# Orders, banks and rows of h shared anew in a graph network kernel on eight cores

## The chip, the cores and the metric

One Trainium2 chip, all eight cores, one launch. The metric is the device time of the slowest core in microseconds. TensorE is called PE here, VectorE DVE, ScalarE ACT and GpSimd POOL. Each runs its own instruction queue in order, and they meet only at semaphores.

## The reference

The input x has 64 batches of 128 tokens by 512 features, adj is a 128 by 128 matrix. Four layers follow each other, each as x = layernorm(x + layer(x)):

```
layer 0: features become nodes (512). Cosine similarity of the nodes' rows, mean over the 64 batches;
         each node keeps its 153 largest other nodes; the kept graph A is normalised by its column sums;
         out = An^T (x adj) + bias
layers 1 and 2: W = adj * adj (elementwise); out = einsum('bnf,nm->bmf', x, W) + bias
layer 3: z_l, z_g, v = x W_lang^T, x W_grav^T, x W_V^T; two kernels over the tokens, one of cosines (relu),
         one exp(-distance^2 / 2 sigma^2), both masked by adj without its diagonal, each row divided by its sum;
         K = gate * K_l + (1 - gate) * K_g; out = (K v) W_O^T
```

## The kernel before, in words

Every core computes the whole similarity (16 groups of 4 batches) and the graph; of the four layers each core does its own 8 batches, as two groups g = 0 and 1 of G = 4 rows b. All products of 32-bit values are made of 16-bit parts: a high part (cast by ACT), a low part (the remainder, by DVE or POOL) and three matmuls, hi*hi, hi*lo, lo*hi (`product3`, lines 477 to 479). A 512-column product of one row and one weight tile is therefore three matmuls.

The order of the work is written out by hand, once for each engine, as a list of calls. A semaphore counts each kind of step, and a step waits for the count at which its input is there. The index of a step in its count comes from an order list: `MIX_ORDER`, `SPLIT_ORDER`, `DEV_ORDER`, `TR_ORDER`, `WIDE_ORDER`. The accumulators are eight banks of PSUM, shared in turn by tables: `MIX_BANK`, `FIRST_MIX_BANK`, `WIDE_BANK`, `TR_BANK`, `M_BANK`.

The steps that the change and the prediction touch:

- End of the graph's search (DVE): `add_kept` (L1423) adds the last kept part, `judge` (L1455) writes `found`, PE counts it with `count_found` (L563), `gather` brings the count to an integer, and `repair` loads it into a register and branches over a full search that is needed only where rows were missed; then it signals `a_done`. PE's `degrees` (L588) waits for `a_done`; DVE turns the degrees into scale columns (`dcol`, L1564 to L1579), PE spreads them (`spread_degrees`, L596), DVE makes the graph's four tiles (`normalised_graph`, L1586), ACT casts each (L1141), and PE starts layer 0 with `spread_first` (L629, L630, L635).
- `product(2, d)` is the last of three weight products, W_V by W_O, in four tiles d of 12 matmuls; ACT makes its high part (`product_hi`, L991), DVE the low part (`m_rest`, L1541). `xw` is x by adj (split by ACT L1019, DVE L1547).
- A layer of a group: stage A is `spread` (layer 0), B and C are `mix` of layers 1 and 2, in one bank each row. DVE's `add_up` (L1618, L1623) takes a bank into t_sb with the row's sum and frees it (`mix_used`). ACT's `deviations` (L1100) squares it, DVE's `variance` (L1652), ACT's `root_of` (L1028, L1030) and DVE's refine (L1642 to L1657) give 1/std, which is multiplied into the next layer's weights: high by ACT (`weights_split`, L1046), low by DVE (`norm_weights`, L1672). The rows themselves are split by `sum_split` (ACT, L1040) and `sum_rest` (DVE L1637, POOL L2027, L2029). `shift` and `take_shift` carry the mean.
- After layer 2: `h_rows` normalises four rows of h, two on ACT (L1033), two on POOL (L2034). PE turns h (`turn_h`, L680, four transposes to each j), ACT and DVE split it (`ht_split` L1057, `ht_rest` L1677). Layer 3: `yt` (three to twelve matmuls), `u_product`, `grams`, the two kernels, `turn_k`, `kt_rest`, `ku`; their splits are `yt_split`, `u_split` (L1065) and `yt_rest`, `u_rest` (L1685).
- DVE's queue around group 0's h reads: last sum of layer 2, variance, `add_up(0,1,3)`, norm, then group 1's layer 0 statistics and weights, then `ht_rest(0,0)`. PE's reads: turn_h(0,0), turn_h(0,1), the shift and the four mixes of group 1's layer 1, turn_h(0,2), turn_h(0,3), the four yt(GRAV, 0, j).

## Time and profile before

| | |
|---|---|
| median of 3 runs | 308.86 us (308.4 to 309.04) |
| the profiled execution | 308.81 us |
| its span on the slowest core (core 6) | 307.1 us |
| spans of the eight cores | 303.5 to 307.1 us |
| busy of that span | PE 87%, DVE 76%, ACT 57%, POOL 46% |
| mean granted clock, cores | 0.967 to 0.986 |

The span runs from a core's first to its last instruction. A row of the timeline gives start and duration; an idle time in brackets names who ended it. Matmuls are pipelined, so a 512-column matmul is shown with 0.38 us at full clock while the next starts 0.22 us after it.

### The profile page before, as it was taken

The numbers are of one execution on the slowest core, as the hardware profiler recorded it, in microseconds if no ns is written. First come the engines' busy times: TensorE is split into PE (matmuls) and PEld (weight loads), VectorE is DVE, ScalarE is ACT, GpSimd is POOL, SyncE is SP. The second block draws the span as 40 slices with busy tenths as digits, with TensorE's granted clock in tenths as the row PEclk, the third lists the DMA queues.
The fourth block names the chain that finished last, engine by engine and source line by source line (L and its number), as shares of the span: only waits on it lengthen the run. The fifth ranks groups of instructions, "written<-read, shape, count | busy, mean of one in ns | idle before, by whom it ended". The sixth has DMA issues, their size and how long they took to land.

```text
span 307.1 us, 5717 instructions; the slowest of 8 cores (303.5 to 307.1 us)
## 1 busy us (share of the span) xinstructions
PE 268.3 (87%) x2076; PEld 176.5 (57%) x2076; DVE 234.6 (76%) x581; ACT 175.2 (57%) x372; POOL 141.6 (46%) x186
## 2 busy tenths in 40 slices
PE   0398999999999999999977999879699997899980
PEld 0266777777777789996644454335236563556430
DVE  0889999999999626999994958858826466665874
ACT  3557757766775874016972477697716434244273
POOL 2556776876687799415920742443100212101421
PEclk9999999999999999999998999997989997999995
DMA  7979544544550330052000000000000000000033
GB/s 236 313 216 333 213 139 159 226 164 143 175 221 11 139 139 2 2 205 74 0 3 1 0 2 0 0 3 0 1 0 2 0 2 0 0 2 0 2 130 145
DMA packets 7581, 26.14 MB, mean 85 GB/s; under 512 B 896, under 2 KB 1024, under 8 KB 5632
## 3 DMA queue, kind: packets, MB, share of 16 engines
q1 hardware_dynamic: 7552, 25.76, 24.1%
q8 instruction: 17, 0.28, 0.4%
q14 instruction: 12, 0.10, 0.1%
HBM read 23.66 MB, written 2.10 MB: 84 GB/s over the span
## 4 chain that ended last, share of the span: by engine, by line
PE 51%; DVE 32%; ACT 9%; issue 5%; DMA 2%; POOL 1%; DVEq 0%; POOLq 0%; ACTq 0%
PE bank L490 8%; PE bank L498 8%; PE bank L477 6%; PE bank L478 6%; PE bank L479 6%; PE bank L503 5%; PE bank L500 5%; DVE ws_hi L1362 4%; DVE ss L1259 3%; PE bank L501 2%; ACT t L1100 2%; DMA h_sb<-x_turned 2%; DVE arena L1685 2%; DVE ws_lo L1672 1%; DVE bound L1377 1%
## 5 line engine op out<-in xcount | busy, mean ns | idle before, releaser
L498 PE MATMUL bank<-arena 128*128 128x512 f16 (+3 forms) x256 | 70.4, 301 | 1.4 <-DVE arena L1289 1.4
L500 PE MATMUL bank<-arena 128*128 128x384 f16 (+1 forms) x192 | 52.6, 274 | 0.0
L503 PE MATMUL bank<-arena 128*128 128x384 f16 (+1 forms) x192 | 52.5, 274 | 0.0
L490 PE MATMUL bank<-ident,y_f 128*128 128x128 f32 x256 | 39.8, 280 | 12.5 <-POOL y_f L1934 12.5
L501 PE MATMUL bank<-arena 128*128 128x128 f16 x256 | 49.6, 220 | 0.0
L1289 DVE TENSOR_TENSOR arena<-bank,arena 128x512 f16<-128x512 f32 x64 | 42.5, 681 | 4.8 <-ACT arena L905 4.7
L1259 DVE TENSOR_REDUCE ss<-t_sb 128x8 f32<-128x1024 f32 x32 | 38.7, 1210 | 7.6 <-ACT t_sb L893 7.6
L905 ACT ACTIVATE arena<-bank 128x512 f16<-128x512 f32 x64 | 37.6, 589 | 4.7 <-PE bank L490 4.7
L490 PEld LDWEIGHTS bank<-ident,y_f 128*128 128x128 f32 x256 | 30.7, 145 | 13.2 <-issue 11.3
L477 PE MATMUL bank<-arena 128*128 128x512 f16 (+1 forms) x100 | 31.8, 334 | 4.2 <-DVE arena L1685 2.9
L501 PEld LDWEIGHTS bank<-arena 128*128 128x128 f16 x256 | 25.1, 98 | 12.7 <-issue 0.4
L478 PE MATMUL bank<-arena 128*128 128x512 f16 (+1 forms) x100 | 32.0, 335 | 0.0
L479 PE MATMUL bank<-arena 128*128 128x512 f16 (+1 forms) x100 | 31.8, 334 | 0.0
L1685 DVE SCALAR_TENSOR_TENSOR arena<-bank,arena 128x512 f16<-128x512 f32 x24 | 16.1, 686 | 17.5 <-ACT arena L1065 17.5
L498 PEld LDWEIGHTS bank<-arena 128*128 128x128 f16 x256 | 25.1, 98 | 4.5 <-ACT arena L905 1.2
L1065 ACT ACTIVATE arena<-bank 128x512 f16<-128x512 f32 x24 | 14.0, 591 | 20.0 <-PE bank L479 19.9
L1934 POOL TENSOR_TENSOR y_f<-h_sb,rs 128x512 f32<-128x512 f32 x16 | 16.2, 1039 | 14.0 <-DVE rs L1281 12.8
L503 PEld LDWEIGHTS bank<-arena 128*128 128x128 f16 x192 | 18.8, 98 | 5.0 <-issue 0.2
L500 PEld LDWEIGHTS bank<-arena 128*128 128x128 f16 x192 | 18.8, 98 | 4.7 <-issue 0.2
L899 ACT ACTIVATE rs<-ssm 128x16 f32<-128x16 f32 (+1 forms) x17 | 3.7, 215 | 26.1 <-DVE ssm L1268 26.1
L477 PEld LDWEIGHTS bank<-arena 128*128 128x128 f16 x100 | 9.9, 99 | 13.7 <-issue 5.9
L2021 POOL TENSOR_TENSOR pool_held<-ones 128x1 f32<-128x1 f32 x4 | 0.8, 193 | 33.9 <-DVE nmr L1657 33.9
(280 smaller groups left out, 683.9 us busy)
## 6 DMA issues: line engine op xcount, KB each, us to landing
o_sb<-x_turned SPq DMA_DIRECT2D x3, 1024.0 KB, 8.5
t<-x_turned SPq DMA_DIRECT2D x3, 1024.0 KB, 5.1
wg_both<-x_turned SPq DMA_DIRECT2D x3, 1024.0 KB, 4.7
wl_both<-x_turned SPq DMA_DIRECT2D x3, 1024.0 KB, 4.9
h_sb<-x_turned SPq DMA_DIRECT2D x3, 1024.0 KB, 5.2
arena<-x_own SPq DMA_DIRECT2D x2, 1024.0 KB, 6.6
h_sb<-x_turned SPq DMA_DIRECT2D x2, 512.0 KB, 6.0
o_sb<-L_gnn_W_grav SPq DMA_DIRECT2D x1, 1024.0 KB, 5.1
```

Source lines behind the costliest of these rows:

```text
L477: eng.matmul(dst, a_hi, b_hi, start=start, stop=False)
L478: eng.matmul(dst, a_hi, b_lo, start=False, stop=False)
L479: return eng.matmul(dst, a_lo, b_hi, start=False, stop=stop)
L490: last = eng.transpose(XT_BANK[n % len(XT_BANK)][:, c], xn_f[:, b, c], ident[:, :])
L498: last = eng.matmul(S_BANK[t][:, r], hi[:, c], hi[:, r], start=first, stop=False)
L500: eng.matmul(S_BANK[t][:, off], hi[:, c], lo[:, off], start=False, stop=False)
L501: last = eng.matmul(CROSS_BANK[t][:, c], hi[:, c], lo[:, c], start=first, stop=end)
L503: last = eng.matmul(S_BANK[t][:, off], lo[:, c], hi[:, off], start=False, stop=False)
L905: eng.activation(xn_part(q, HI, b), XT_BANK[n % len(XT_BANK)][:, :], ACT.Copy).then_inc(xnhi_done, 1)
L1259: eng.tensor_reduce(ss[:, half.start * T:half.stop * T], sqr[:, half, :].rearrange("p b (t m) -> p (b t) m", t=T), AX.X, ALU.add).then_inc ...
L1289: eng.tensor_tensor(xn_part(q, LO, b), XT_BANK[n % len(XT_BANK)][:, :], xn_part(q, HI, b), ALU.subtract).then_inc(xnlo_done, 1)
L1685: eng.scalar_tensor_tensor(out=dst, in0=WIDE(kind, g, j)[:, :], scalar=scale, in1=hi, op0=ALU.mult, op1=ALU.subtract).then_inc(wide_used, 1)
```

## The change

Each engine's written list is changed, and the tables that go with it:

- PE: three of the four e steps of product(2,1) go ahead of `count_found`; product(2,2) is cut anew around `degrees` and `spread_degrees`. turn_h(0,2) and yt(GRAV,0,0) go ahead of group 1's layer 1. yt(LANG,1,1) goes ahead of grams(GRAV,1).
- DVE: `repair` goes ahead of m_rest(0). xw_rest(0,0) and (0,1) go behind the scale columns, and m_rest(1) between graph tiles 0 and 1. Layer 1's sums of group 0 start before xw_rest(1,2) and (1,3); `norm_weights` is cut in two so that sums go between. `h_rows` for rows 2 and 3 is DVE's. ht_rest(0,j), ht_rest(1,0) and (1,1) and yt_rest come earlier.
- ACT: layer 1's deviations of group 0 go ahead of group 1's row 0; layer 2's root and h_rows(0) and ht_split(0,j) come earlier; ht_split(1,0) and (1,1) go ahead of rectify(0).
- POOL: loses `h_rows`, and its sum_rest(0,1,0) comes after group 0's layer 1.
- Banks: group 1's layer 1 uses banks 1, 2, 0, 1 and its layer 2 banks 1, 2, 5, 7 (before: 1 and 2 in turn for all), with the waits that this needs. `USED_ORDER` says in which order `add_up` frees banks, since it is no longer the order of `MIX_ORDER`.

```diff
...
         h_act = sem("h_act")
-        h_pool = sem("h_pool")
+        h_dve = sem("h_dve")
         pe_tr = sem("pe_tr")
...
         FIRST_MIX_BANK = [bank[1], bank[3], bank[4], bank[5]]
+        SECOND_MIX_BANK = [bank[1], bank[2], bank[0], bank[1]]
+        THIRD_MIX_BANK = [bank[1], bank[2], bank[5], bank[7]]
         WIDE_BANK = [bank[3], bank[4], bank[0]]
...
         def mix_bank(n):
-            banks = FIRST_MIX_BANK if n <= LAST_OF_FIRST else MIX_BANK
-            return banks[n % len(banks)]
+            stage, g, b = MIX_ORDER[n]
+            if n <= LAST_OF_FIRST:
+                return FIRST_MIX_BANK[n % len(FIRST_MIX_BANK)]
+            if stage in "BC":
+                return (SECOND_MIX_BANK if stage == "B" else THIRD_MIX_BANK)[b]
+            return MIX_BANK[n % len(MIX_BANK)]
...
-        SPLIT_ORDER = [row for row in MIX_ORDER if row[0] in "AB"]
+        SPLIT_ORDER = ([("A", 0, b) for b in ROWS] + [("B", 0, b) for b in ROWS] + [("A", 1, b) for b in ROWS]
+                       + [("B", 1, b) for b in ROWS])
         hi_on_pool = lambda row: row[0] == "B" and row[2] < 2
...
-        DEV_ORDER = MIX_ORDER
+        DEV_ORDER = ([("A", 0, b) for b in ROWS] + [("B", 0, b) for b in ROWS] + [("A", 1, 0), ("A", 1, 1)]
+                     + [("C", 0, b) for b in ROWS] + [("A", 1, 2), ("A", 1, 3)] + MIX_ORDER[mix_at("B", 1, 0):])
         dev_at = lambda layer, g, b: DEV_ORDER.index(("ABCK"[layer], g, b))
+
+
+        USED_ORDER = ([("A", 0, b) for b in ROWS] + [("B", 0, 0), ("A", 1, 0)] + [("B", 0, b) for b in range(1, G)]
+                      + MIX_ORDER[mix_at("A", 1, 1):])
+        used_at = lambda stage, g, b: USED_ORDER.index((stage, g, b))
...
                 if earlier:
-                    eng.wait_ge(mix_used, earlier[-1] + 1)
+                    eng.wait_ge(mix_used, used_at(*MIX_ORDER[earlier[-1]]) + 1)
...
                 mix_free(mix_at(stage, g, b))
+                if (layer, g, b) == (1, 1, 2):
+                    eng.wait_ge(prod_used, 3 * T)
+                if (layer, g) == (2, 1) and b >= 2:
+                    eng.wait_ge(tr_used, tr_at(f"H{b}", 0) + 1)
                 product3(MIX(stage, g, b)[:, :], ws_hi[:, g, b, :], ws_lo[:, g, b, :],
...
                 if j == 0:
+                    if g == 1:
+                        eng.wait_ge(mix_used, used_at("C", 1, 2) + 1)
                     eng.wait_ge(h_act, 2 * (g + 1))
-                    eng.wait_ge(h_pool, 2 * (g + 1))
+                    eng.wait_ge(h_dve, 2 * (g + 1))
                 n = tr_at(f"H{j}", g)
...
                     eng.wait_ge(tr_used, tr_at("H3", g) + 1)
+                    eng.wait_ge(mix_used, used_at("C", 1, 3) + 1)
                 else:
...
             xw(0, 2)
+            product(2, 1, triangle=False, some=range(3))
             count_found()
-            product(2, 1, triangle=False)
+            product(2, 1, triangle=False, some=range(3, T))
+            product(2, 2, triangle=False, some=range(1))
             degrees()
-            product(2, 2, triangle=False, some=range(2))
+            product(2, 2, triangle=False, some=range(1, 3))
             spread_degrees()
-            product(2, 2, triangle=False, some=range(2, T))
+            product(2, 2, triangle=False, some=range(3, T))
...
             turn_h(0, 1)
+            turn_h(0, 2)
+
+            eng.wait_ge(prod_lo, 2 * T)
+            yt(GRAV, 0, 0)
             shift(1, 1)
...
                 mix(1, 1, b)
-            turn_h(0, 2)
             turn_h(0, 3)
-
-            eng.wait_ge(prod_lo, 2 * T)
-            yt(GRAV, 0, 0)
             yt(GRAV, 0, 1)
-            eng.wait_ge(prod_used, 3 * T)
+            eng.wait_ge(mix_used, used_at("B", 1, 2) + 1)
             yt(GRAV, 0, 2)
...
             yt(LANG, 1, 0)
+            yt(LANG, 1, 1)
             grams(GRAV, 1)
             turn_k(0)
-            yt(LANG, 1, 1)
             yt(LANG, 1, 2)
...
                 assert not hi_on_pool(("AB"[layer], g, b))
-                eng.wait_ge(mix_used, mix_at("AB"[layer], g, b) + 1)
+                eng.wait_ge(mix_used, used_at("AB"[layer], g, b) + 1)
                 eng.activation(t_hi[g][:, b, :], t_sb[g][:, b, :], ACT.Copy).then_inc(thi_done, 1)
...
                 n = dev_at(layer, g, b)
-                eng.wait_ge(mix_used, mix_at("ABCK"[layer], g, b) + 1)
+                eng.wait_ge(mix_used, used_at("ABCK"[layer], g, b) + 1)
                 if n >= len(squares):
...
             xw_split(1, 3)
+            for b in ROWS:
+                deviations(1, 0, b)
+            root_of("ln1", 0)
+            sum_split(1, 0, 2)
+            weights_split(2, 0)
+            sum_split(1, 0, 3)
             deviations(0, 1, 0)
             sum_split(0, 1, 0)
-            for b in ROWS:
-                deviations(1, 0, b)
-            sum_split(1, 0, 2)
-            root_of("ln1", 0)
-            sum_split(1, 0, 3)
-            weights_split(2, 0)
             deviations(0, 1, 1)
             sum_split(0, 1, 1)
-            deviations(0, 1, 2)
-            sum_split(0, 1, 2)
             for b in ROWS:
...
             root_of("ln2", 0)
+            deviations(0, 1, 2)
+            h_rows(0)
+            sum_split(0, 1, 2)
             deviations(0, 1, 3)
-            h_rows(0)
+            ht_split(0, 0)
             root_of("ln0", 1)
+            ht_split(0, 1)
+            weights_split(1, 1)
             sum_split(0, 1, 3)
-            weights_split(1, 1)
-            ht_split(0, 0)
-            ht_split(0, 1)
             product_hi(2, 3, m_hi, M_SCALE)
+            ht_split(0, 2)
             deviations(1, 1, 0)
             deviations(1, 1, 1)
+            yt_split(GRAV, 0, 0)
             deviations(1, 1, 2)
-            ht_split(0, 2)
             deviations(1, 1, 3)
...
             root_of("ln1", 1)
+            yt_split(GRAV, 0, 1)
+            weights_split(2, 1)
             sum_split(1, 1, 3)
-            yt_split(GRAV, 0, 0)
-            weights_split(2, 1)
-            yt_split(GRAV, 0, 1)
             yt_split(GRAV, 0, 2)
...
             u_split(0, 2)
-            rectify(0)
             ht_split(1, 0)
             ht_split(1, 1)
+            rectify(0)
             u_split(0, 3)
...
             yt_split(LANG, 1, 0)
+            yt_split(LANG, 1, 1)
             copy_gram(GRAV, 1)
             turned_split(kt_hi[:, :], "K", 0, K_SCALE)
-            yt_split(LANG, 1, 1)
             yt_split(LANG, 1, 2)
...
+            repair()
             m_rest(0)
-            repair()
-            m_rest(1)
-            xw_rest(0, 0)
-            xw_rest(0, 1)
...
+            xw_rest(0, 0)
+            xw_rest(0, 1)
             eng.wait_ge(db_done, 1)
             normalised_graph(0)
+            m_rest(1)
             normalised_graph(1)
...
+            def h_rows(g):
+                eng.wait_ge(norm_ready, r_at("ln2", g) + 1)
+                eng.memset(held[:, 0:1], 0.0)
+                for b in (2, 3):
+                    eng.tensor_scalar(h_two[g][:, b, :], t_sb[g][:, b, :], rstd[:, g, 2, b:b + 1], nmr[:, g, 2, b:b + 1],
+                                      ALU.mult, ALU.add).then_inc(h_dve, 1)
+
             def take_shift(layer, g):
...
             def norm_weights(layer, g):
+                norm_of_weights(layer, g)
+                weights_rest(layer, g)
+
+            def norm_of_weights(layer, g):
...
                 shift_of(layer, g).then_inc(shift_ready, 1)
+
+            def weights_rest(layer, g):
+
                 s = adj_at(layer + 1, g)
...
             norm_weights(0, 0)
+            take_shift(1, 0)
+            add_up(1, 0, 0)
+            add_up(0, 1, 0)
+            for b in range(1, G):
+                add_up(1, 0, b)
             xw_rest(1, 2)
-            add_up(0, 1, 0)
             xw_rest(1, 3)
-            take_shift(1, 0)
-            for b in ROWS:
-                add_up(1, 0, b)
             variance(1, 0)
+            norm_of_weights(1, 0)
+            add_up(0, 1, 1)
+            weights_rest(1, 0)
             sum_rest(1, 0, 2)
-            norm_weights(1, 0)
+            add_up(0, 1, 2)
             sum_rest(1, 0, 3)
-            add_up(0, 1, 1)
-            add_up(0, 1, 2)
             take_shift(2, 0)
...
             variance(2, 0)
+            norm(2, 0)
+            h_rows(0)
             add_up(0, 1, 3)
-            norm(2, 0)
             variance(0, 1)
-            norm_weights(0, 1)
+            ht_rest(0, 0)
+            norm_of_weights(0, 1)
+            ht_rest(0, 1)
+            weights_rest(0, 1)
+            m_rest(3)
             sum_rest(0, 1, 3)
             take_shift(1, 1)
-            ht_rest(0, 0)
             add_up(1, 1, 0)
             add_up(1, 1, 1)
-            ht_rest(0, 1)
+            ht_rest(0, 2)
             add_up(1, 1, 2)
             add_up(1, 1, 3)
-            m_rest(3)
-            ht_rest(0, 2)
+            yt_rest(GRAV, 0, 0)
             variance(1, 1)
...
             sum_rest(1, 1, 2)
-            norm_weights(1, 1)
+            norm_of_weights(1, 1)
+            yt_rest(GRAV, 0, 1)
+            weights_rest(1, 1)
             sum_rest(1, 1, 3)
-            yt_rest(GRAV, 0, 0)
-            yt_rest(GRAV, 0, 1)
             yt_rest(GRAV, 0, 2)
...
             norm(2, 1)
+            h_rows(1)
             yt_rest(LANG, 0, 1)
...
             refine_lang(0)
+            ht_rest(1, 0)
+            ht_rest(1, 1)
             whole_gram(0)
             gravity_degrees(0)
-            ht_rest(1, 0)
-            ht_rest(1, 1)
             u_rest(0, 3)
...
             yt_rest(LANG, 1, 0)
+            yt_rest(LANG, 1, 1)
             half_distances(1)
             kt_rest(0)
-            yt_rest(LANG, 1, 1)
             yt_rest(LANG, 1, 2)
...
                 if hi_on_pool(row):
-                    eng.wait_ge(mix_used, mix_at(*row) + 1)
+                    eng.wait_ge(mix_used, used_at(*row) + 1)
                     eng.tensor_copy(t_hi[g][:, b, :], t_sb[g][:, b, :]).then_inc(thi_pool, 1)
...
                 eng.tensor_tensor(t_lo[g][:, b, :], t_sb[g][:, b, :], t_hi[g][:, b, :], ALU.subtract).then_inc(tlo_pool, 1)
-
-            def h_rows(g):
-                hold("ln2", g)
-                for b in (2, 3):
-                    eng.tensor_scalar(h_two[g][:, b, :], t_sb[g][:, b, :], rstd[:, g, 2, b:b + 1],
-                                      nmr[:, g, 2, b:b + 1], ALU.mult, ALU.add).then_inc(h_pool, 1)
...
                 sum_rest(0, 0, b)
-            sum_rest(0, 1, 0)
             sum_rest(1, 0, 0)
             sum_rest(1, 0, 1)
+            sum_rest(0, 1, 0)
             sum_rest(0, 1, 1)
             sum_rest(0, 1, 2)
-            h_rows(0)
             sum_rest(1, 1, 0)
             sum_rest(1, 1, 1)
-            h_rows(1)
             for g in range(NG):
```

## Rows read from the trace of the kernel before

**Rows 1.** Cores: span in us, mean granted TensorE clock.
```profile
core 5: 303.5 us, clock 0.986
core 6: 307.1 us, clock 0.967
core 7: 306.9 us, clock 0.973
```

**Rows 2.** Waits of PE, 125 to 308 us: us in total, times, longest.
```profile
PE bank L477 <- DVE arena L1685: 4.8, 4, 2.9
...
PE bank L477 <- DVE wg_both L1623: 1.2, 2, 0.9
```

**Rows 3.** Windows, core 6: length, busy PE, PEld, DVE, ACT, POOL, PEclk, DMA.
```profile
160.00:164.00 4.00, 4.00 (x12) 1.66 (x11) 1.59 (x5) 0.00 (x0) 0.00 (x0) 0.58 0.01 2
...
256.00:260.00 4.00, 4.00 (x13) 1.85 (x14) 2.53 (x4) 1.79 (x3) 0.00 (x0) 0.57 0.00 0
...
170.00:175.00 5.00, 4.62 (x32) 2.51 (x32) 4.83 (x7) 2.91 (x6) 4.52 (x4) 1.00 0.00 0
```

**Rows 4.** Chain of waits: start, us, what (one matmul step each).
```profile
163.39 0.43 PE bank L478
...
176.62 0.22 PE bank L478
```

**Rows 5.** Windows, core 5.
```profile
255.00:259.00 4.00, 4.00 (x22) 2.07 (x21) 3.19 (x5) 1.72 (x3) 0.00 (x0) 1.00 0.00 0
```

**Rows 6.** Timeline, core 5, degrees: start, us, engine, line, out<-in, count.
```profile
162.43 0.95 PE L588 MATMUL bank<-ones,ws_lo 128*128 128x1 f32 x8
```

**Rows 7.** Timeline, core 6, from degrees to spread_first.
```profile
164.03 0.97 PE L588 MATMUL bank<-ones,ws_lo 128*128 128x1 f32 x8
...
166.69 0.15 DVE L1564 TENSOR_SCALAR dcol<-bank 128x4 f32<-128x4 f32 x1
...
168.07 0.65 PE L596 MATMUL bank<-ident,dcol 128*128 128x128 f32 x4 [1.76 <-DVE dcol L1577]
...
168.84 2.72 DVE L1586 SCALAR_TENSOR_TENSOR arena<-o_sb,dcol,bank 128x512 f32<-128x512 f32 x4 [0.75 <-PE bank L596]
...
170.40 0.38 PE L629 MATMUL bank<-arena 128*128 128x512 f16 x1 [0.38 <-ACT arena L1141]
```

**Rows 8.** Timeline, core 6, GpSimd and VectorE at layer 1's statistics.
```profile
193.90 1.66 POOL L2029 TENSOR_TENSOR arena<-t_sb,arena 128x512 f16<-128x512 f32 x1
...
194.47 1.11 DVE L1642 TENSOR_TENSOR r_t<-r 128x4 f32<-128x4 f32 x1
```

**Rows 9.** Timeline, core 6, layer 2's norm to yt(GRAV,0,3), and the last output.
```profile
204.33 0.17 DVE L1652 TENSOR_SCALAR half_var<-dev_sum 128x4 f32<-128x4 f32 x1 [1.95 <-ACT below L1100]
...
205.87 1.50 ACT L1033 ACTIVATE arena<-t_sb,nmr,rstd 128x512 f32<-128x512 f32 x2
...
207.71 1.26 PE L680 MATMUL bank<-ident,arena 128*128 128x128 f32 x8 [2.04 <-POOL arena L2034]
...
211.31 0.74 DVE L1623 SCALAR_TENSOR_TENSOR wg_both<-bank,shifted,bias_row 128x512 f32<-128x512 f32 x1
...
221.36 0.38 PE L477 MATMUL bank<-arena 128*128 128x512 f16 x1 [2.91 <-DVE arena L1685]
...
301.47 0.54 DVE L1780 TENSOR_SCALAR t<-wg_both,rstd,nmr 128x512 f32<-128x512 f32 x1
```

**Rows 10.** Timeline, core 6, turn_h(1,2), grams(GRAV,1), copy_gram, ku(0,0).
```profile
255.32 1.46 PE L680 MATMUL bank<-ident,h_sb 128*128 128x128 f32 x8 [1.74 <-DVE wl_both L1677]
...
266.78 0.23 PE L477 MATMUL bank<-wl_both,arena 128*128 128x128 f16 x1 [0.97 <-DVE arena L1685]
...
269.67 0.60 ACT L1078 ACTIVATE arena<-bank 128x512 f32<-128x512 f32 x1 [3.22 <-PE bank L479]
...
273.16 0.38 PE L477 MATMUL bank<-arena 128*128 128x512 f16 x1
```

**Rows 11.** Timeline, core 7, degrees.
```profile
163.93 0.95 PE L588 MATMUL bank<-ones,ws_lo 128*128 128x1 f32 x8
```

**Rows 12.** Windows, core 7.
```profile
256.00:260.00 4.00, 4.00 (x14) 1.71 (x14) 2.33 (x4) 1.70 (x3) 0.00 (x0) 0.57 0.00 0
```

## The prediction

> **What bounds the kernel now.** The cores first [rows 1]: core 6 is the slowest with 307.1 us, core 7 needs 306.9, core 5 only 303.5, and the granted clock follows the same order. PE has most of the work, so it should be full, and is not. In the list of what PE waits for after 125 us [rows 2] a few lines are one event each: 2.9 us for yt's low part, and in the timeline 2.04 for the rows of h [rows 9] and 1.74 for ht_rest [rows 10]. The cores have these gaps in the same places and lengths, so they come from the written order. A second cost hangs on them. In four stretches of four microseconds core 6's granted clock is 0.57 or 0.58, which is 1.2 GHz for most of the stretch (the first and last of the four in [rows 3]), and each stands behind a gap of 1.7 to 2.9 us. A 512-column matmul step takes 0.43 us there and 0.22 at full clock [rows 4]: a stretch costs PE about 4 x (1 - 0.57) = 1.7 us. Core 5 has the same gaps and full clock in the last stretch [rows 5]: a gap does not bring low clock every time.
>
> The change touches three stages. I replay each engine's queue in its new order with durations from the rows. All times are on core 6's clock of before; what an earlier stage gives shifts all that follows and is added at the end.
>
> **Front, 157 to 171 us.** Before [rows 7]: xw(0,2) ends at 157.6, PE waits for `found` until 159.5, runs product(2,1) at low clock and starts degrees at 164.03. VectorE answers at 166.69, since m_rest(1) and two xw_rest stand ahead of it; then spread_degrees 168.07, graph tile 0 168.84, spread_first 170.40. The new order puts 9 of the 12 matmuls (9 x 0.216 = 1.9) into the first gap, so the count of `found` stays at 159.6. Six more (1.3) and the count (0.4) follow, and PE is at degrees by 161.3. It must then have a_done, which stands behind add_kept (ends 161.0) and a register load and a branch on VectorE, which have no rows. Bounds: not before 161.0; and core 5, whose search ended at the same time and whose clock was full, started degrees at 162.43 [rows 6] with m_rest(0) (0.6) still ahead of the branch. So degrees starts between 161.3 and 162.3; I take 161.7, near the low end, for core 5's PE had only just arrived. The dcol steps start 1.0 later (162.7) and take 168.07 - 166.69 = 1.4 (164.1); PE fills that with six matmuls. Two xw_rest (1.3) stand after them and ahead of tile 0: 165.4, and spread_first 1.56 later as before, 166.95. m_rest(1) (0.65), the low part put between tiles 0 and 1, ends at 166.7, in time for its bank, but makes tile 1's cast late by 0.4 for PE. Gain on core 6: 170.40 - 166.95 - 0.4 = 3.05. That m_rest(0) comes later costs nothing: its reader waits for counts that are there by 166.7.
>
> **Middle, 187 to 232 us.** VectorE now takes layer 1's shift right after the weights. add_up(1,0,0) ends 188.5, add_up(0,1,0) 189.15 (0.65 each), so mix(1,0,3) goes at 189.3 and spread(1,1) at 189.9 instead of 190.5. ScalarE's four deviations of layer 1 end at 192.05 instead of 193.3, since A's row no longer stands ahead, and GpSimd is then idle. Before, it was in an operation of 1.66 us while tiny VectorE steps took up to 1.11 us [rows 8] instead of 0.16; that 1 us goes. The statistics come at 193.7, ws_lo at 194.5, and PE, which ends the spreads at 195.1, no longer waits for them. The mixes of layer 2 end at 198.3 instead of 200.3, the last after sum_rest(1,0,3) at 197.5, and product(2,3) ends at 203.5. add_up of layer 2 starts at 197.75, its deviations end at 201.35 instead of 204.3, and from there to the rows of h it is 205.87 - 204.33 = 1.5 as before [rows 9]: 202.95. Two rows on ScalarE take 1.5 [rows 9], to 204.45. The other two, on VectorE instead of GpSimd, take 2 x 0.54, the price of the same form at the end [rows 9], and are done at 204.0. The turns start at 204.6 against 207.71: 3.1.
>
> Half of that is spent again. ScalarE carries sum_split, deviation, two ht_split, root, ws_hi (1.3), sum_split and product_hi in one line to 210.15; m_rest(3), sum_rest and take_shift follow on VectorE. mix(1,1,2) now needs m_rest(3) for bank 0 and goes at 210.95, and add_up(1,1,0) starts at 211.75, 0.4 later than before [rows 9]. But turn_h(0,2) and yt(GRAV,0,0) are done by then, and the big wait shrinks: ht_rest(0,2) ends 213.7, add_up(1,1,2) 214.35, yt_rest(0,0) 215.65, ht_rest(0,3) 217.15. So yt(GRAV,0,2), with its new wait, runs from 215.05 to 217.0, and yt(GRAV,0,3) starts at 217.25 instead of 221.36 [rows 9]: 4.1. The 24 matmuls from there take 5.2 at full clock; with no long gap ahead I drop the low clock of 222 to 226 (1.7). C's four banks instead of two drop the 0.9 that the third mix waited [rows 2]; the weights (220.4) and the last sum_rest (221.05) are there when PE comes at 222.45. grams(GRAV,0) starts 4.1 + 1.7 + 0.9 = 6.7 earlier. Group 1's h rows (1.1 us on VectorE at 239) lie in its idle time.
>
> VectorE's and GpSimd's overlap is a place where the change could hurt: rows 8 show small steps stretched from 0.16 to 1.11. From rows, a meeting of an h row with a GpSimd operation costs 0 to 1.66; GpSimd's neighbours end at 199.5 and start at 205 in my order, so I take 0.
> The Trainium skill, SBUF — State Buffer, section "Who interferes with whom", says that VectorE's two-port forms, tensor_scalar among them, and GpSimd lock each other out for a whole instruction, so that moving h rows to VectorE invites such a block. By that rule the sum would be one GpSimd operation longer if they met.
>
> **Late, 250 to 273 us.** turn_h(1,2) waited 1.74 us [rows 10] for ht_rest(1,0), behind whole_gram and gravity_degrees; low clock followed. Now ht_rest(1,0) and (1,1) end at 252.6 and 253.2, PE turns at 253.45, and two yt end at 256.65. spread_norm_column then waits for ht_rest(1,3) until 257.25, a new stall of 0.6. grams(GRAV,1) starts at 264.2 without a wait instead of 266.78 [rows 10], although yt(LANG,1,1) comes ahead of it. But ku(0,0) must have kt_rest, behind copy_gram and half_distances, 3.45 after the grams' end (269.7 to 273.16 [rows 10]). yt(LANG,1,1) no longer covers that: ku comes at 267.1 + 3.45 = 270.55 instead of 273.16, with a new gap of 1.2. Gain 2.6 on core 6, 1.7 of it clock; 1.0 on a core without the low stretch. From 273 on nothing changes.
>
> **The sum.** Core 6: 3.05 + 6.7 + 2.6 = 12.35, span 294.75. Core 7 started degrees at 163.93, at full clock like core 5 [rows 11], so its front gives 162.43 - 161.7 for the count plus the 0.6 behind it, 1.3; its last stretch was low too [rows 12]: 306.9 - 1.3 - 6.7 - 2.6 = 296.3, now the slowest. The profiled execution took 308.81 with a span of 307.1; 1.7 lies around it. 296.3 + 1.7 = 298.0; its 308.81 is the median 308.86 within 0.05. A measurement of this kernel can tell about 0.2% (0.6 us) from no change.
>
> **Rivals.**
> A. The clock takes part back. The new order leaves gaps of 1.5 (before spread_first), 1.45 (before turn_h(0,2)) and 1.2 (before ku). The rows show low clock behind 1.74 and more, and full clock after the 1.76 at 168.07 [rows 3, 7]. If two of the new gaps bring it on the path, 2 x 1.7 = 3.4: 301.4. For it: they lie near the mark. Against: all are shorter than any that did it.
> The Trainium skill, TensorE: Matmul & The Clock Gate, section "A second HAM failure mode: psum-queue depth-cycling", says that short idles between groups of matmuls can already make the clock swing; by that rule rival A holds, though no stretch of this trace shows it for gaps so short.
> B. The wait only moves. ScalarE is nearly full from 204.5 to 217. If its line runs 3 us slower than I lay it out, mix(1,1,2) and ht_split(0,3) are 3 late and PE waits there instead: 301. With A also, 304.
> C. The change does not do what it says in front: the branch, not m_rest(0), sets a_done, and core 7 gains nothing there: 298.0 + 1.3 = 299.3.
> D. Slower. PE now holds shift(1,1) and mix(1,1,*), group 1's layers, behind turn_h(0,2) and so behind group 0's h. Each microsecond by which ht_rest(0,0) is late reaches the end. It decides from 10.8 us after the planned 207.15, at 218; 12 late gives 310. It would take a wait in ScalarE's or VectorE's line that I misread: before, h was there at 207.6.
>
> **How the numbers follow.** Forecast (all three stages, 295.5 to 300) 0.58; A 0.13; B 0.15; C 0.07; A and B taking everything, no change, 0.03; D 0.04. Faster 0.93, same 0.03, slower 0.04. The low end: a_done at its early bound, the new stalls and one more low stretch gone, 298.0 - 0.4 - 1.8 - 1.0 = 294.8. The high end is B with A, 304.
>
> **What would show it.** Right: degrees within 2.5 us of the count; spread_first 3 us earlier on core 6; no PE gap over 1.7 after 157; turns of h near 201.5 (204.6 - 3.05); under 0.5 idle before yt(GRAV,0,3); no wait before turn_h(1,2) and one of about 1.2 before ku(0,0). Wrong: a gap of 2 us or more on PE between 200 and 220, or granted clock near 0.57 where PE is full.

## The result, and the profile after

The changed kernel takes 297.32 us (median of four runs, 297.24 to 297.42). The kernel before, run beside it, takes 308.86, so 11.5 us more; the ratio is 0.961, 95% interval 0.9584 to 0.9637. The prediction was 298.0, in a range of 294.8 to 304.0. Some executions, whatever the kernel, in which some cores show a lower clock for long, take several per cent longer; they, and cores 0 and 1 in e2_middle's profile, are left out of all times, ratios and tables here.

The profiled execution took 297.24 us. The first rows are the page's busy times and the shares of the chain that ended last:

```profile
PE 262.6 (89%) x2076; PEld 175.3 (59%) x2076; DVE 235.0 (80%) x587; ACT 174.8 (59%) x372; POOL 138.3 (47%) x180
...
PE 49%; DVE 34%; ACT 8%; issue 5%; DMA 2%; POOL 1%; DVEq 0%; POOLq 0%; ACTq 0%
```

The busy shares rose (PE from 87% to 89%, DVE from 76% to 80%) because the span is shorter; PE's busy time itself fell from 268.3 to 262.6 us and DVE's stayed (234.6 and 235.0). The view of the cores answers [rows 1]:

```profile
core 0: 295.5 us, clock 0.993
...
core 5: 294.1 us, clock 0.994
core 6: 293.7 us, clock 0.990
core 7: 295.1 us, clock 0.993
```

Core 6 was the slowest and is the fastest; no core's clock is under 0.990, where those three had 0.967 to 0.986. The list of PE's waits (core 0, from 125 us; total, times, longest) answers [rows 2]:

```profile
PE bank L642 <- ACT arena L1163: 1.5, 1, 1.5
PE bank L777 <- DVE wl_both L1713: 1.4, 1, 1.4
PE bank L699 <- DVE arena L1713: 1.3, 1, 1.3
PE bank L490 <- DVE arena L1713: 1.1, 1, 1.1
PE bank L490 <- DVE arena L1721: 0.9, 2, 0.6
```

The wait of 2.9 for yt's low part is gone, and no line holds a gap over 1.51. (L490 is the L477 of before, L699 the L680, L1713 the L1677.) PE's timeline on core 6, at the places that the prediction times, answers [rows 7, 9, 10]:

```profile
161.64 1.05 PE L601 MATMUL bank<-ones,ws_lo 128*128 128x1 f32 x8 [0.40 <-DVEq L1495]
...
166.94 0.38 PE L642 MATMUL bank<-arena 128*128 128x512 f16 x1 [1.50 <-ACT arena L1163]
...
200.96 1.09 PE L699 MATMUL bank<-ident,arena 128*128 128x128 f32 x8 [0.66 <-ACT arena L1055]
...
213.06 0.39 PE L490 MATMUL bank<-arena 128*128 128x512 f16 x1
...
220.97 0.22 PE L490 MATMUL bank<-arena 128*128 128x128 f16 x1
...
246.71 0.62 PE L777 MATMUL bank<-ident,rstd 128*128 128x128 f32 x4 [1.41 <-DVE wl_both L1713]
...
259.96 0.39 PE L490 MATMUL bank<-arena 128*128 128x512 f16 x1 [1.08 <-DVE arena L1713]
```

These are degrees, spread_first, the turn of h, yt(GRAV,0,3), grams(GRAV,0), spread_norm_column(0) and ku(0,0). The windows of core 6 answer [rows 3]: where they had a granted clock of 0.57 or 0.58, it is 1.00.

```profile
160.00:164.00 4.00, 3.60 (x20) 1.78 (x18) 2.71 (x14) 1.65 (x3) 0.00 (x0) 1.00 0.01 2
208.00:212.00 4.00, 3.55 (x19) 1.96 (x20) 3.69 (x11) 3.66 (x10) 3.47 (x4) 1.00 0.01 2
256.00:260.00 4.00, 2.92 (x23) 1.59 (x21) 2.77 (x5) 1.68 (x3) 0.00 (x0) 1.00 0.00 0
```

**A finer measure than the span.** The moment at which the graph's search ends (the count of `found`) differs by up to 2.5 us between the cores of one execution, in no fixed pattern, and the latest core sets the time. From there on the cores agree almost exactly. So the table splits PE's timeline at two rows: from the count's first matmul to the first of degrees (a), and from there to the end of the last matmul (b). For core 6 of the changed kernel these are 161.64 - 159.54 = 2.10 and 285.95 - 161.64 = 124.31.

| kernel | a, us | b, us, number of cores |
|---|---|---|
| before | 2.83 (2), 4.06 to 4.52 (6) | 131.80 (1), 133.3 to 133.4 (5), 135.1 (2) |
| e4_filled | 2.83 (8) | 131.7 to 131.8 (8) |
| changed | 2.10 to 2.12 (8) | 124.28 to 124.37 (8) |
| e1_front | 2.10 (8) | 131.0 to 131.2 (3), 132.7 (3), 134.4, 135.6 |
| e2_middle, cores 2 to 7 | 2.83 (5), 4.51 (1) | 125.43 (3), 127.13 (3) |
| e3_late | 2.83 (3), 4.20 to 4.52 (5) | 132.8 to 133.0 (8) |
| e5_low_first | 2.10 (8) | 124.29 to 124.34 (8) |
| e6_h_on_pool | 2.10 (8) | 124.29 to 124.33 (8) |
| e7_two_banks | 2.10 (8) | 125.94 to 125.98 (5), 127.65 (3) |
| e8_late | 2.10 (8) | 122.55 to 122.60 (8) |
| e9_all | 2.10 (8) | 122.01 to 122.10 (8) |
| e10_pe_order | 2.10 (8) | 126.1 to 127.3 (8) |
| e11_rows_later | 2.10 (8) | 124.60 to 124.70 (8) |
| e12_all_later | 2.10 (8) | 122.33 to 122.40 (6), 124.00 (2) |

Within a kernel the cores mostly stand in steps of about 1.7 us (1.65 to 1.7 in e2_middle, e7_two_banks and e12_all_later, 1.3 to 1.8 before and in e1_front): that is one low stretch of the clock on the path. A low stretch that PE's next waits can absorb does not show in b. e10_pe_order has no such steps and is taken up below.

### The profile page after: what moved, and what is told of

The parts are those of the page before. It is cut to its first block, busy times and chain, and to the rows that moved or that the text cites. A ratio compares the mean times of both kernels' runs of the same rounds, so it can differ in the third digit from the quotient of the medians.

```text
span 295.5 us, 5721 instructions; the slowest of 8 cores (293.7 to 295.5 us)
## 1 busy us (share of the span) xinstructions
PE 262.6 (89%) x2076; PEld 175.3 (59%) x2076; DVE 235.0 (80%) x587; ACT 174.8 (59%) x372; POOL 138.3 (47%) x180
## 4 chain that ended last, share of the span: by engine, by line
PE 49%; DVE 34%; ACT 8%; issue 5%; DMA 2%; POOL 1%; DVEq 0%; POOLq 0%; ACTq 0%
PE bank L503 8%; PE bank L511 8%; PE bank L490 6%; PE bank L516 6%; PE bank L513 5%; PE bank L492 5%; PE bank L491 5%; DVE ws_hi L1384 5%; DVE ss L1281 3%; DMA h_sb<-x_turned 2%; PE bank L514 2%; ACT t L1122 2%; DVE bound L1399 1%; DVE arena L1721 1%; DVE arena L1311 1%
## 5 line engine op out<-in xcount | busy, mean ns | idle before, releaser
L490 PE MATMUL bank<-arena 128*128 128x512 f16 (+1 forms) x100 | 31.1, 328 | 1.8 <-DVE arena L1713 1.1
L491 PE MATMUL bank<-arena 128*128 128x512 f16 (+1 forms) x100 | 31.2, 328 | 0.0
L492 PE MATMUL bank<-arena 128*128 128x512 f16 (+1 forms) x100 | 31.2, 328 | 0.0
L2077 POOL TENSOR_TENSOR arena<-arena,adj_off 128x512 f32<-128x512 f32 x2 | 2.5, 1270 | 40.7 <-ACT arena L1109 40.7
L490 PEld LDWEIGHTS bank<-arena 128*128 128x128 f16 x100 | 9.8, 98 | 10.6 <-DVE arena L1713 2.5
```

Source lines behind the costliest of these rows:

```text
L490: eng.matmul(dst, a_hi, b_hi, start=start, stop=False)
L491: eng.matmul(dst, a_hi, b_lo, start=False, stop=False)
L492: return eng.matmul(dst, a_lo, b_hi, start=False, stop=stop)
```

## The experiments

**Is the low clock a cost of its own?** The kernel before, with matmuls that nothing reads put into its five longest gaps. The order of all the rest is untouched.

```diff
+            def fill(dst, n):
+                for _ in range(n):
+                    eng.matmul(dst[:, :], wv_hi[:, 0, 0:P], wv_hi[:, 0, :], start=True, stop=True)
...
             yt(GRAV, 0, 2)
+            fill(bank[5], 12)
             yt(GRAV, 0, 3)
```

> The kernel before with five of PE's gaps filled by matmuls whose result nobody reads (8 before the count, 7 before spread_degrees, 8 before turn_h(0,0), 12 before yt(GRAV,0,3), 7 before turn_h(1,2), each 0.22 us, shorter in sum than the gap). It adds work and changes no order. Theory (low clock follows the gaps and costs 1.7 us in each stretch where PE is the bound, so 3.4 to 5 us of the change's gain is clock): granted clock full to the last gap, 305.2 us, ratio 0.988. Rival (the low stretches lie beside the path, all of the gain is order): 308.9. Second rival (low clock does not hang on the gaps): stretches stay at 0.57 and 308.9.

Measured: ratio 0.9894 (0.9857 to 0.9931), 3.3 us less. Each of the five filled gaps still ends with 0.2 to 0.4 us of waiting, so the fill delays nothing. Core 6, windows:

```profile
160.00:164.00 4.00, 4.00 (x24) 2.36 (x23) 2.39 (x7) 0.60 (x1) 0.00 (x0) 1.00 0.01 2
...
220.00:224.00 4.00, 4.00 (x20) 1.83 (x19) 1.50 (x3) 0.60 (x1) 0.00 (x0) 1.00 0.00 0
...
256.00:260.00 4.00, 4.00 (x20) 1.81 (x19) 2.81 (x6) 0.60 (x1) 0.00 (x0) 1.00 0.00 0
```

No window of any core shows a low clock, and all eight cores have b = 131.7. That is also the value of core 2 of before (131.80), whose one low stretch behind degrees, from 208 to 212, was absorbed by the waits behind it. So the clock holds 3.3 of the 11.5 us, and 8.2 must come from the order alone. Both rivals fall.

**The three stages alone.** e1_front: the kernel before with the new front of PE and VectorE.

```diff
+            product(2, 1, triangle=False, some=range(3))
             count_found()
-            product(2, 1, triangle=False)
+            product(2, 1, triangle=False, some=range(3, T))
...
-            m_rest(0)
             repair()
-            m_rest(1)
-            xw_rest(0, 0)
-            xw_rest(0, 1)
+            m_rest(0)
...
```

> The kernel before with the front part alone (product(2,1) cut around the count, repair first, xw_rest behind the scale columns, m_rest(1) between tiles 0 and 1). Theory (the sum): from the count of found to spread_first 7.4 us instead of 10.9 on cores that had low clock there and 9.2 on those that had not, so 3.3 or 1.8 us less; the slowest core is one of the latter, so 307.0 us, ratio 0.994. The middle's gaps of 2.04 and 2.91 and the late one of 1.74 stay. Rival (the low clock only moves to a later stretch): no gain, ratio 0.999 or more.

Measured: 0.9956 (0.9927 to 0.9984), with the forecast 0.994 inside the interval and the rival's 0.999 outside. Part of what the rival feared is there all the same: one core has three low stretches behind degrees, and another one of double length and a late one, with b of 134.4 and 135.6 (before, the longest was 135.1).

e2_middle: the changed kernel with front and end as before.

> The kernel before with the middle part alone (layer orders, h rows on VectorE, turn_h(0,2) and yt(GRAV,0,0) early, banks for B and C of group 1). Theory: the middle stands for itself; grams(GRAV,0) comes 7 to 8 us earlier, 301.2 us, ratio 0.975, low clock left near the count of found on some cores and after the late gap of 1.74. Rival (the middle needs the front's order, as the engines reach it otherwise late): under 5 us, 304 or more. Second rival: new low clock at the gap of 1.3 before turn_h(0,2), 1.7 us less gain: 303.

Measured: 0.9794 (0.9745 to 0.9844), from two runs only, 301.90 and 302.67 us, so the time alone does not separate 301.2 from 303. The table does: b is 125.43 on the cores without a low stretch, 6.3 less than e4_filled's 131.73, so the middle stands for itself; the three cores with 127.13 have their low stretch behind the late gap of 1.74, and none of the six has one behind the gap before turn_h(0,2).

e3_late: the kernel before with the late edits.

```diff
+            yt(LANG, 1, 1)
             grams(GRAV, 1)
             turn_k(0)
-            yt(LANG, 1, 1)
...
+            ht_rest(1, 0)
+            ht_rest(1, 1)
             whole_gram(0)
             gravity_degrees(0)
-            ht_rest(1, 0)
-            ht_rest(1, 1)
...
```

> The kernel before with the late part alone (ht of group 1, j 0 and 1, ahead of the whole gram; yt(LANG,1,1) ahead of grams(GRAV,1)). Theory: the wait of 1.74 before turn_h(1,2) is gone and with it the low clock at 256 us; new waits of 1.4 before spread_norm_column(0) and 1.1 before ku(0,0); 2.3 us less on cores that had low clock there, 0.6 on the others: 306.9 us, ratio 0.993. Rival (the moved waits cost as much as the removed one, and the gain of the whole lay elsewhere): 308.6 or more.

Measured: 0.9958 (0.9933 to 0.9984), less gain than the 0.993 expected, but the rival's 308.6 or more (0.999) lies outside. Here the 2.91 us gap before yt(GRAV,0,3) stays, and all eight cores have a low stretch behind it.

At full clock the stages add up. The front gives 2.83 - 2.10 = 0.73 in a and 131.73 - 130.99 = 0.74 in b; the middle 131.73 - 125.43 = 6.30; the late part 131.73 - (133.00 - 1.68) = 0.41. In b that is 7.45, and e4_filled to the changed kernel is 131.73 - 124.31 = 7.42. In time the parts alone give less together (0.9956 x 0.9794 x 0.9958 = 0.971, with wide intervals) than the whole (0.961), since each leaves gaps behind which the clock falls (e1_front and e3_late those of 2.0 and 2.9, e2_middle those of 1.9 and 1.74).

**What in the front?** e5_low_first puts one edit back.

```diff
+            m_rest(0)
             repair()
-            m_rest(0)
```

> The changed kernel with one thing put back: VectorE forms the low part of the rest (m_rest(0)) ahead of the repair of the neighbours, as before the change. The theory says that VectorE's own line up to a_done sets the start of the degrees: in the changed kernel they began 2.1 us after the count on every core, in the kernel before 2.84 us (core 5), and the step between is the rest's. So the degrees come 0.6 to 0.75 us later, all that hangs on them as well, and the kernel takes 297.9 to 298.0 us where the changed one takes 297.3. The rival says that what remains between the count and a_done is a branch and the fetch of its code, which run beside the rest: then the degrees stay at 2.1 to 2.3 us after the count and the time at 297.3.

Measured: 297.23 us, ratio 0.9619 (0.9589 to 0.9649); the rival is right. VectorE on core 6 of this kernel, and PE's degrees:

```profile
161.60 0.15 DVE L1485 CAST found_int<-found_sum 128x1 int32<-128x1 f32 x1
161.69 0.69 DVE L1445 TENSOR_TENSOR ws_lo<-ws_lo,o_sb 128x512 f32<-128x512 f32 x1
162.29 0.68 DVE L1563 SCALAR_TENSOR_TENSOR arena<-bank,arena 128x512 f16<-128x512 f32 x1
...
162.99 1.05 PE L601 MATMUL bank<-ones,ws_lo 128*128 128x1 f32 x8 [0.40 <-DVEq L1495]
```

and VectorE on core 6 of the changed kernel, whose degrees start at 161.64:

```profile
160.25 0.15 DVE L1485 CAST found_int<-found_sum 128x1 int32<-128x1 f32 x1
160.33 0.69 DVE L1445 TENSOR_TENSOR ws_lo<-ws_lo,o_sb 128x512 f32<-128x512 f32 x1
161.69 0.69 DVE L1563 SCALAR_TENSOR_TENSOR arena<-bank,arena 128x512 f16<-128x512 f32 x1 [0.66 <-ACT arena L1013]
```

Degrees start 1.24 us after the end of `found_int` in both (162.99 - 161.75, 161.64 - 160.40). The step L1563 fits between the sum and the branch without moving it. What made the front faster is PE's side (in the kernel before, 12 matmuls of 0.216 and the count stood between, 2.83) and, for the 0.74 in b, that m_rest(1) and the two xw_rest no longer stand ahead of the scale columns (argued from the order; this one was not run apart).

**What in the middle?** e6_h_on_pool gives rows 2 and 3 of h back to GpSimd.

```diff
-            def h_rows(g):     # VectorE
-                eng.wait_ge(norm_ready, r_at("ln2", g) + 1)
...
+            def h_rows(g):     # GpSimd
+                hold("ln2", g)
...
```

> The changed kernel with rows 2 and 3 of h formed on GpSimd again and not on VectorE. The theory says that the rows' engine is worth little by itself: the turns of h wait 0.2 to 0.4 us longer for GpSimd's 1.6 us step than for VectorE's 1.1 us one, and the time is 297.4 to 297.8 us. The rival says that the new split is most of the middle's gain, since the slower step stands in the line that every turn waits for: then grams(GRAV,0) comes over 1.5 us later and the time is over 298.8. A second rival says that VectorE was the fuller engine, and that taking 1.1 us from it gives 296.5.

Measured: 297.07 us, 0.9615 (0.9586 to 0.9644). PE, core 6:

```profile
203.00 1.06 PE L699 MATMUL bank<-ident,arena 128*128 128x128 f32 x8 [0.98 <-POOL arena L2067]
205.12 0.75 PE L699 MATMUL bank<-ident,arena 128*128 128x128 f32 x4 [1.05 <-DVE arena L1706]
```

The first turn waits 0.98 instead of 0.66, the third 1.05 instead of 1.34: the same sum, 2.03 and 2.00. The first wait grew by 0.3 as the theory said, but the second gave it back, so its 297.4 to 297.8 did not come. b is the changed kernel's, 124.3: who makes these rows is worth nothing, as ht_rest is what comes last anyway. (GpSimd forms them here ahead of sum_rest(0,1,2), before the change behind it.) Both rivals fall.

e7_two_banks gives the second group's layers 1 and 2 only banks 1 and 2, in turn.

```diff
-        SECOND_MIX_BANK = [bank[1], bank[2], bank[0], bank[1]]
-        THIRD_MIX_BANK = [bank[1], bank[2], bank[5], bank[7]]
+        SECOND_MIX_BANK = [bank[1], bank[2], bank[1], bank[2]]
+        THIRD_MIX_BANK = [bank[1], bank[2], bank[1], bank[2]]
```

> The changed kernel with the sums B and C of the second group of mixes on two banks in turn and not on three. The theory says that the third bank carries a part of the middle's gain: the mix that follows must wait until the sum before it is read, a gap of 0.9 to 1.3 us in front of a mix of layer 2 where the changed kernel has 0.6, and the time is 298.3 to 298.6 us. The rival says that these mixes wait for VectorE's rows anyway, not for a bank, and the time stays within 0.3 us of 297.3.

Measured: 300.16 us, 0.9706 (0.9677 to 0.9736): 2.8 us above the changed kernel, more than either had said. The table shows both terms: b is 1.65 longer on five cores, and on three another 1.7. PE in front of mix(1,1,2), core 4, then core 6, and core 6 at the third mix of layer 2:

```profile
209.82 0.43 PE L490 MATMUL bank<-y_f,ws_hi 128*128 128x512 f16 x1 [2.17 <-DVE wg_both L1645]
...
208.44 0.38 PE L490 MATMUL bank<-y_f,ws_hi 128*128 128x512 f16 x1 [2.17 <-DVE wg_both L1645]
...
221.22 0.38 PE L490 MATMUL bank<-y_f,ws_hi 128*128 128x512 f16 x1 [1.04 <-DVE wg_both L1645]
```

The two waits of 0.60 and 0.66 in front of these mixes became one of 2.17, which neither had foreseen; the one of 1.04 in layer 2 is the theory's. The windows behind it, core 4 first:

```profile
210.00:212.00 2.00, 2.00 (x6) 0.82 (x5) 1.60 (x5) 1.66 (x6) 1.92 (x3) 0.50 0.00 0
...
210.00:212.00 2.00, 2.00 (x13) 1.03 (x11) 1.60 (x6) 2.00 (x6) 1.81 (x3) 1.00 0.02 4
```

The same gap to 0.01 us brought 1.2 GHz on core 4 and none on core 6.

e10_pe_order puts back PE's order alone.

```diff
-            turn_h(0, 2)
-
-            eng.wait_ge(prod_lo, 2 * T)
-            yt(GRAV, 0, 0)
             shift(1, 1)
             for b in ROWS:
                 mix(1, 1, b)
+            turn_h(0, 2)
             turn_h(0, 3)
+
+            eng.wait_ge(prod_lo, 2 * T)
+            yt(GRAV, 0, 0)
```

> The changed kernel with TensorE's own order around the second group's layer 1 put back as before the change (the shift and the four mixes ahead of turn_h(0,2) and yt(GRAV,0,0)), while VectorE, ScalarE and the banks stay as changed. The theory says that the middle's gain hangs on TensorE having work that is ready while the weights of layer 1 are formed: the gap of 1.34 us grows to about 2.1, ScalarE and VectorE, which have ht(0,2) ahead in their lists, stand behind it, and a gap of over 2 us opens before the fourth yt of the graph, where the changed kernel has 0.14; the time is 299.5 to 300.5 us. The rival says that the gain lies in the banks and in VectorE's and ScalarE's orders alone, and the time stays within 0.5 us of 297.3.

Measured: 299.81 us, 0.968 (0.9655 to 0.9705); the time is the theory's, and the rival falls. Core 4 is the one core of the eight without a low stretch. Its PE:

```profile
204.09 0.38 PE L666 MATMUL bank<-nmr,w_f 128*128 128x4 f32 x2 [2.00 <-DVE nmr L1686]
204.96 0.39 PE L490 MATMUL bank<-y_f,ws_hi 128*128 128x512 f16 x1 [0.48 <-DVE ws_lo L1708]
...
207.02 0.38 PE L490 MATMUL bank<-y_f,ws_hi 128*128 128x512 f16 x1 [0.60 <-DVE arena L1563]
...
208.49 0.38 PE L490 MATMUL bank<-y_f,ws_hi 128*128 128x512 f16 x1 [0.66 <-DVE wg_both L1645]
...
214.92 0.39 PE L490 MATMUL bank<-arena 128*128 128x512 f16 x1 [0.87 <-DVE arena L1713]
```

and core 5, one of those with a low clock, with a window behind the gap:

```profile
205.15 0.59 PE L666 MATMUL bank<-nmr,w_f 128*128 128x4 f32 x2 [2.00 <-DVE nmr L1686]
...
206.00:210.00 4.00, 3.99 (x10) 1.44 (x11) 3.45 (x11) 1.22 (x3) 0.53 (x1) 0.50 0.00 0
```

The first gap is as expected; that before yt(GRAV,0,3) is 0.9 and not over 2. On core 4 these waits sum to 4.61 us, against 2.74 in the changed kernel (1.34, 0.60, 0.66, 0.14), and b is 126.12, which is 1.81 longer: at full clock the order alone costs that. The other seven ran at a low clock behind the gap of 2.00 (0.50 from 206 to 210 on core 5). There the slower matmuls filled the waits of 0.60 and 0.66, so that on six of them b is only 0.0 to 0.5 us longer than on core 4, and 1.1 on core 5. What two matmul groups ahead of the weights buy is therefore first of all work for PE while the weights are formed.

**The late gaps.** e8_late.

```diff
-            spread_norm_column(0)
             yt(GRAV, 1, 2)
+            spread_norm_column(0)
...
-            half_distances(1)
             kt_rest(0)
+            half_distances(1)
```

> The changed kernel with its two longest late gaps taken away: spread_norm_column(0) is issued behind the next tile of yt of the graph instead of ahead of it (1.41 us of waiting), and VectorE forms the rest of kt ahead of the half distances of the second group (1.08 us of waiting at ku). The theory, that what bounds the kernel is the sum of TensorE's gaps wherever they lie, says 297.3 - 1.3 - 1.0 = 295.0 us. The rival says that the end is set by VectorE's line (chain share 34%), so that the time stays within 0.5 us of 297.3 and the gaps come back in front of the last matmuls.

Measured: 295.10 us, 0.9553 (0.9524 to 0.9582), the theory's 295.0; the rival falls. b falls by 1.74, not by 2.3: the gap of 1.08 is gone and that of 1.41 is 0.72. That the time fell by 2.2 is in part luck: the search on the latest core also ended 0.4 us earlier than in the changed kernel's profile (160.94, 161.33), which these edits do not touch.

e11_rows_later adds a wait in GpSimd.

```diff
             def lang_rows(g):
                 eng.wait_ge(relu_done, g + 1)
...
+                eng.wait_ge(cg_ready, g + 1)
```

> The changed kernel with one wait more: GpSimd's rows of the cosine kernel (lang_rows, 1.27 us) start only when VectorE has written coef. The theory says that VectorE's step for coef, 128x4, takes 0.99 us only because GpSimd's operation runs beside it, and 0.16 to 0.2 us without: ht_rest(1,2) and (1,3) come 0.8 us earlier, the gap before spread_norm_column falls from 1.41 to about 0.6 us, and the time is 296.5 us. The rival says that the step is slow for another reason (it reads gate, it is the last of a chain): then it stays at 0.99 us, and the time is 297.3 or, since GpSimd is late, above.

VectorE's step for coef in the kernel before, core 6, where it was just as slow:

```profile
253.69 0.98 DVE L1740 TENSOR_SCALAR coef<-inv_deg,gate 128x4 f32<-128x4 f32 x1
```

VectorE and GpSimd in the changed kernel, core 6, ahead of the rest of h:

```profile
243.58 0.18 DVE L1775 RECIPROCAL inv_deg<-deg_c 128x4 f32<-128x4 f32 x1
243.79 0.99 DVE L1776 TENSOR_SCALAR coef<-inv_deg,gate 128x4 f32<-128x4 f32 x1
...
243.49 1.27 POOL L2084 TENSOR_TENSOR arena<-arena,adj_off 128x512 f32<-128x512 f32 x1 [4.89 <-ACT arena L1114]
```

and with the wait, core 5, with PE at spread_norm_column(0) and at the second group's turn of K:

```profile
244.15 0.23 DVE L1776 TENSOR_SCALAR coef<-inv_deg,gate 128x4 f32<-128x4 f32 x1
...
244.52 1.27 POOL L2085 TENSOR_TENSOR arena<-arena,adj_off 128x512 f32<-128x512 f32 x1 [5.58 <-DVE coef L1776]
...
246.32 0.62 PE L777 MATMUL bank<-ident,rstd 128*128 128x128 f32 x4 [0.67 <-DVE wl_both L1713]
...
279.04 0.66 PE L787 MATMUL bank<-ident,arena 128*128 128x128 f32 x4 [1.40 <-POOL arena L2098]
```

The step takes 0.23 without GpSimd beside it and 0.99 with it, and the gap falls from 1.41 to 0.67: the meeting with GpSimd is the cause. The reciprocal just ahead ran beside the same GpSimd operation and kept its 0.18. But the wait holds for the second group too. There VectorE stands 1.54 us for the rows, and the turn of K waits 1.40 instead of 0.33. 1.07 lost and 0.74 won leave 0.33, and b grew by 0.30. The time did not fall to 296.5: the runs took 297.54 to 299.49, ratio 0.9658 (0.9622 to 0.9694). The wait for the first group alone was not tried.

**Together.** e9_all has e8_late's edits and a shorter front, e12_all_later the wait as well.

```diff
             repair()
-            m_rest(0)
+            xw_rest(0, 0)
...
-            xw_rest(0, 0)
             xw_rest(0, 1)
...
             xw_rest(0, 2)
+            m_rest(0)
...
-            eng.wait_ge(prod_used, 2 * T + 2)
+            eng.wait_ge(prod_used, 2 * T + 1)
             spread_first((0, 1))
```

> The version with the two late gaps taken away (as in e8_late) and a shorter front: xw_rest(0,0) fills VectorE's idle time behind the repair in place of m_rest(0), which goes behind xw_rest(0,2), and spread_first waits for one low part less. The theory, that a gap of TensorE is worth its length, says that graph tile 0 comes 0.6 us earlier, the gap of 1.5 us before spread_first shrinks to 0.9, and the time is 0.5 to 0.6 us below e8_late's 295.1: 294.5 us. The rival says that tile 0 comes earlier but the rest of layer 0 waits for VectorE's rows, so that the 0.6 comes back as gaps before 176 us and the time stays 295.1.

> e9_all with the wait of e11_rows_later added. The theory says that the gap of 0.72 us which e8_late still has before the graph's yt of the second group goes too, since VectorE's coef step is 0.8 us shorter: 0.6 to 0.7 us below e9_all, 293.9 us. The rival says that GpSimd's later rows make the scaling of the cosine kernel late and a new gap takes the 0.7 us back: the same time as e9_all.

e9_all: 295.05 us, 0.9529 (0.9506 to 0.9553). Its gap before spread_first is 0.95 us instead of 1.50, and b is shorter than e8_late's by 0.5 to 0.6 on every core, as the theory said. The medians, 295.05 and 295.10, do not show it, and the forecast 294.5 did not come: in its profiled execution three cores ended their search between 161.5 and 161.7, where e8_late's latest was 160.9, and the two kernels ran on different chips. It beats the changed kernel by 2.3 us. e12_all_later: 295.25 to 297.07, 0.9561 (0.953 to 0.9592), not the theory's 293.9: as its rival says, a new gap takes the gain back. Its b is 0.34 longer than e9_all's for the reason of e11_rows_later, and two cores lost 1.65 more. Windows of core 4, one of the two:

```profile
276.00:278.00 2.00, 0.94 (x5) 0.21 (x3) 1.46 (x4) 0.47 (x1) 0.99 (x1) 1.00 0.00 0
278.00:280.00 2.00, 1.05 (x6) 0.63 (x7) 1.14 (x3) 1.62 (x6) 0.28 (x1) 1.00 0.00 0
280.00:284.00 4.00, 4.00 (x12) 1.47 (x11) 1.98 (x7) 2.47 (x5) 1.70 (x3) 0.57 0.08 32
```

Two gaps, 1.39 and 0.61 us with 0.66 us of transposes between, were followed by clock 0.57 here; six cores with the same gaps stayed at full clock.

**Low clock behind a short gap, at no cost.** The changed kernel's profile shows none, but all later runs except e10_pe_order keep its gap before turn_h(0,2), 1.34 us (1.05 in e6_h_on_pool), and behind it ten cores have it: one in e5_low_first, three in e6_h_on_pool, one each in e8_late and e9_all, three in e11_rows_later, one in e12_all_later. Core 6 of e5_low_first, PE's first step behind the gap and a window:

```profile
204.74 0.96 PE L699 MATMUL bank<-ident,arena 128*128 128x128 f32 x4 [1.34 <-DVE arena L1713]
...
205.00:209.00 4.00, 4.00 (x16) 2.12 (x15) 3.42 (x12) 2.76 (x7) 0.00 (x0) 0.58 0.00 0
```

The waits of 0.60 and 0.66 before mix(1,1,2) and mix(1,1,3) are gone on these cores, filled by the slower matmuls, and their b is within 0.1 us of that of the other cores. A low stretch costs its 1.7 us only where no wait follows that can take it up.

## Why the prediction was right, and where its terms were off

- **What bounds the kernel.** Right: gaps fixed by the written order, and low clock behind them. e4_filled measures the second alone; a stretch on the path costs about 1.7, as forecast. Not each one lies on it: before, core 6 was also low from 208 to 212, but its b holds only two stretches, for in e4_filled PE waits 1.56 us at mix(1,1,2) at full clock where before the slow matmuls filled that time.
- **Front.** Right to 0.1: degrees 161.64 (161.7), the spread of the scales 164.14 (164.1), spread_first 166.94 (166.95). The loss at tile 1 was 0.14 and not 0.4. The reason given for the bound was wrong, though: the branch, not m_rest(0), sets a_done, as rival C had it (e5_low_first), so that 161.7 came true is partly luck. Rival C's price did not follow, since core 7's degrees had waited for PE's 12 matmuls and not for a_done; core 7 gained 0.73 in a.
- **Middle.** The mechanism is right, the size too small by 1.1. On core 6, with the front's shift of 3.05, the turns of h were due at 201.55 and came at 200.96, yt(GRAV,0,3) at 214.2 and came at 213.06, grams(GRAV,0) at 222.3 and came at 220.97. Of these 1.3 us on core 6, 0.26 is the front's, 0.33 lies ahead of the turns of h, 0.55 between them and yt(GRAV,0,3), 0.2 behind. I had charged ScalarE's and VectorE's line too much (rival B feared the opposite). VectorE's rows of h, which I priced, are worth nothing (e6_h_on_pool); the banks are worth 1.65, and on three of eight cores another 1.7 of low clock (e7_two_banks).
- **Late.** The term that was too large: 2.6 on core 6, of it 0.9 for the order (1.7 was clock); the order gave 0.41. The step that failed is "spread_norm_column then waits for ht_rest(1,3) until 257.25, a new stall of 0.6": it was 1.41. ku's gap was 1.08 (1.2). The missing 0.8 is VectorE's coef step beside GpSimd, which e11_rows_later takes away. The step took 0.98 in the kernel before as well, so the replay could have had it from there. I had seen the stretched steps in [rows 8] and charged nothing for a meeting; here it lay on the path.
- The Trainium skill, SBUF — State Buffer, section "Who interferes with whom", says that VectorE's two-port forms, tensor_scalar among them, and GpSimd keep each other out for a whole instruction. The case agrees: the coef step ends at 244.78, GpSimd's at 244.76. By that rule the late stall would have been forecast as longer by up to one GpSimd operation (1.27 us); the part of it that the step met made it 0.8 longer.
- **Rival A**, low clock behind gaps of 1.5 and less: its price did not come. In the changed kernel's profile it is absent, 1.00 in the windows behind each gap. The later runs show that its cause is real: on ten cores the clock fell behind the gap before turn_h(0,2), where the waits that follow absorb it, and on two of e12_all_later it fell late, where it cost 1.65. My argument against it, that all these gaps are shorter than any that did it, did not hold; that the one before turn_h(0,2) has waits behind it, I had not seen.
- The Trainium skill, TensorE: Matmul & The Clock Gate, section "A second HAM failure mode: psum-queue depth-cycling", says that short idles between matmul groups can make the clock swing. The changed kernel's trace, with gaps of 1.34, 0.60 and 0.66 us in 6 us and clock 1.00, does not follow it; the ten cores with low clock behind the gap before turn_h(0,2) and the two of e12_all_later do.
- **Rival D** did not come: h was early.
- **The sum.** Core 7: 0.73 (a) + 7.42 (order in b) + 2 x 1.68 (clock) = 11.5, forecast 10.6. On this core, clock counted in, too little in the middle (1.3) and in the front (0.2), too much in the late part (0.5); that the total is within 1 us owes something to errors that cancel. Core 7 came to 295.1 instead of 296.3 (its search also ended 0.2 earlier); the slowest is now core 0 with 295.5, and with 1.7 around it that is the 297.2 of the profiled execution.

## What to carry to other kernels

When cores run the same order, compare them from one common event to the last matmul: the steps between them are the clock's, and what all share is the order's. Look at the windows too, for a low stretch ahead of a wait leaves no step. Fill the gaps of the old kernel with idle matmuls first: one run tells how much of a reordering's gain is clock. Before an engine's small step is priced at its usual 0.2 us on a path, look at what GpSimd runs beside it.
